# The line recurrences of a four-layer image kernel, run as two chains of two images each

## The chip, the cores and the metric

The kernel runs on all 8 cores of one Trainium2 chip. Each core takes 4 of the 32 images and runs the same program on them; the cores exchange nothing. The time of a run is the device time of the slowest core in microseconds (us). TensorE does the matrix products, VectorE and ScalarE elementwise work, GpSimd some more of it, and SyncE issues the transfers.

## What is computed

The reference adds four layers to the input, one after the other, each fed with a normalised copy of the running sum: a mix of 3x3 convolutions, a state-space block, a depthwise 5x5 convolution, and last four recurrences over the lines of the image. Only the last layer is touched here:

```python
def _scan_fwd(slices, w, b):
    def step(carry, s):
        new = s + relu(conv1d(carry, w, b))      # 9 taps, 32 channels to 32
        return (new, new)
...
rows = jnp.moveaxis(x, 2, 0)
rows = _scan_fwd(rows, w_d, b_d)     # 56 rows, downwards
rows = _scan_bwd(rows, w_u, b_u)     # upwards
cols = jnp.moveaxis(y, 3, 0)
cols = _scan_fwd(cols, w_r, b_r)     # the same over the columns
cols = _scan_bwd(cols, w_l, b_l)
```

So there are four passes over 56 lines. In each, a line is the old line plus the rectified 1-D convolution of the line just computed. The two forward passes have 55 steps and the two backward passes 54, 218 in all, and each step needs the one before it. The images are independent of each other.

## The kernel before

Until about 975 us the kernel does the first three layers and the last normalisation. The line passes run from there to 1176 us, and the output is turned and stored by 1190 us.

A line of a core is 32 channels x 56 pixels x 4 images. It is kept as 128 partitions x 56 elements: the partitions hold 4 neighbouring pixels x 32 channels (a "quarter" is 32 partitions, one pixel of the four), and along the free dimension lie 14 blocks of pixels (QB) with the 4 images (B) innermost. STEP is 56. The rows of an image lie in the buffer ROWS_T, the columns in COLS_T.

One step of a pass works like this. ScalarE has long before put the line plus the bias into BIASED (`add_bias`, L1882). TensorE puts this slice into the accumulator bank with a product by the identity (`put_slice`, L1794), then adds the convolution of the previous line (L1833): three bands (the block of four pixels itself, its left and its right neighbour), each as two products with 64 weight columns that write 64 of the 128 output partitions. The operands are float32, and each such product stands in the trace as two weight loads and two matmuls. VectorE then writes the maximum of the accumulator and the old line over the line (L1983), which is the same as adding the rectified value. Two semaphores hand the work over: `s_cv` counts finished convolutions (two increments a line, one for each 64-column product of the last band), `s_line` finished lines. Two banks of PSUM are used in turn, so that the slice of the next line can be put while VectorE reads.

The order of all this is written out by hand in the code of each engine; there is no scheduler. Behind each line TensorE runs one filler: a bf16 product of 128 weight columns and 448 moving columns of zeros into an unused bank (`keep_warm`, L1782).

Around the passes ScalarE has work of its own, in a fixed order: the biases of pass 0, 16 pieces that turn X3 back (L1889), the biases of pass 1, then four groups of pieces that turn ROWS_T into COLS_T (L1897) as soon as the lines of a group are there (after lines 15, 31, 47 and 54 of pass 1), the biases of passes 2 and 3, and in pass 3 the same four groups into OUT (L1909). VectorE turns half of the last group in either case (L1988, L1992). The bias of the first line of a pass waits for the last line but one of the pass before.

## Time and profile before

| | |
|---|---|
| median of 3 runs | 1189.8 us (1188.67 to 1189.88) |
| the profiled execution's own time | 1191.45 us |
| its span on the slowest core (core 4) | 1189.7 us |
| spans of the 8 cores | 1180.8 to 1189.7 us |
| mean granted TensorE clock of the cores | 0.851 to 0.861 |
| PE busy | 838.3 us, 70% |
| VectorE (DVE) busy | 853.6 us, 72% |
| ScalarE (ACT) busy | 775.6 us, 65% |

The shares of busy time are means over stages with different limits: VectorE works without a pause through the second layer and is idle for three quarters of the time in the line passes. Durations of matmuls contain the time through the array, so records of pipelined matmuls overlap, and a PE that is "busy" need not be at its peak. PE is TensorE's matmul records and PEld its weight loads. A bracket behind a row of the timeline gives the idle time of the engine just before it and what ended it.

### The profile page before, as it was taken

What the parts mean: (1) busy time and instruction counts of PE and PEld (TensorE: products, weight loads), DVE (VectorE), ACT (ScalarE), POOL (GpSimd) and SP (SyncE); (2) the same over time, 40 slices, a digit from 0 to 9 for tenths busy, and PEclk for the clock granted to TensorE, in tenths of its full rate; (3) what the DMA queues carried; (4) which work ended last, traced back from release to release, by engine and by line L of the source; (5) the groups of instructions that cost most, each with busy time, mean ns of one, the idle gap of its engine ahead of it and who ended that gap; (6) DMA issues with size and microseconds to landing.
All of it is one profiled execution on the core that took longest, in us unless ns stands there. A gap on an engine that the chain in (4) does not pass through costs nothing. (4 is left out here: it accounts for less than half of the span.)

```text
span 1189.7 us, 19234 instructions; the slowest of 8 cores (1180.8 to 1189.7 us)
## 1 busy us (share of the span) xinstructions
PE 838.3 (70%) x6726; PEld 354.5 (30%) x6733; DVE 853.6 (72%) x941; ACT 775.6 (65%) x1710; POOL 719.0 (60%) x466
## 2 busy tenths in 40 slices
PE   0998646656557666766766676566467889999995
PEld 0443211211112112211221221122112347776773
DVE  4253159899999999999999999999999562222222
ACT  1256668777776777787678678777765239646176
POOL 5100149999998898899889888988998400000001
PEclk9999758888777788888888888887778989999998
DMA  6800186766876666667666676776666000000001
GB/s 149 168 1 1 49 182 152 170 154 155 186 169 150 161 153 154 155 158 174 156 156 160 152 157 141 166 174 156 155 156 128 19 5 3 3 2 2 2 3 55
DMA packets 45300, 136.60 MB, mean 115 GB/s; under 512 B 12728, under 2 KB 18738, under 8 KB 44946
## 3 DMA queue, kind: packets, MB, share of 16 engines
q1 hardware_dynamic: 45202, 135.36, 50.2%
q8 instruction: 53, 0.87, 0.3%
q14 instruction: 45, 0.37, 0.1%
HBM read 107.81 MB, written 16.11 MB: 104 GB/s over the span
## 5 line engine op out<-in xcount | busy, mean ns | idle before, releaser
L703 POOL TENSOR_TENSOR a_arena<-a_arena 128x896 f32<-128x896 f32 x223 | 433.9, 1958 | 70.5 <-PE k_bank L861 32.9
L1157 DVE TENSOR_TENSOR_SCAN a_arena<-k_pair,a_arena 128x898 f32<-128x898 f32 x224 | 447.3, 2012 | 8.2 <-ACT k_pair L1038 7.8
L1038 ACT ACTIVATE k_pair<-a_arena,a_a_neg 128x448 f32<-128x448 f32 x448 | 264.8, 623 | 95.1 <-DVE a_arena L1157 88.4
L847 PE MATMUL k_bank<-a_B,a_sel 96*128 96x448 bf16 x224 | 95.4, 426 | 232.0 <-DVE a_arena L1143 174.0
L1143 DVE TENSOR_TENSOR a_arena<-k_bank,a_arena 128x896 f32<-128x896 f32 x140 | 150.9, 1078 | 44.4 <-PE k_bank L847 26.0
L1220 POOL TENSOR_TENSOR a_arena<-a_BS,a_arena 128x896 f32<-128x896 f32 x84 | 151.9, 1808 | 15.1 <-ACT a_BS L1012 6.7
L1775 POOL TENSOR_TENSOR d_OUT<-d_OUT,d_X3BC 128x896 f32<-128x896 f32 x3 | 6.3, 2084 | 221.0 <-ACT d_OUT L1909 221.0
L861 PE MATMUL k_bank<-a_arena,k_ksel 128*32 128x448 f32 x896 | 129.2, 658 | 1.6 <-DVE a_arena L703 1.6
L847 PEld LDWEIGHTS k_bank<-a_B,a_sel 96*128 96x128 bf16 x224 | 23.5, 105 | 321.0 <-DVE a_arena L1143 207.6
L1782 PE MATMUL k_bank<-d_warm 128*128 128x448 bf16 (+1 forms) x263 | 91.4, 375 | 0.3 <-issue 0.2
L247 PE MATMUL k_bank<-a_arena 96*128 96x448 f32 x168 | 69.4, 569 | 31.2 <-DMA a_arena<-a_arena 31.2
L1455 PE MATMUL k_bank<-k_X,k_w_d 64*64 64x208 f32 (+7 forms) x414 | 86.6, 386 | 0.0
L312 ACT ACTIVATE k_X<-a_XH 32x112 f32<-32x112 f32 x112 | 45.2, 404 | 57.1 <-DVE a_XH L357 54.5
L1983 DVE TENSOR_TENSOR d_ROWS_T<-k_pair,d_ROWS_T 128x56 f32<-128x56 f32 x109 | 23.6, 217 | 77.2 <-PE k_pair L1833 77.2
L1983 DVE TENSOR_TENSOR d_COLS_T<-k_pair,d_COLS_T 128x56 f32<-128x56 f32 x109 | 23.6, 217 | 76.8 <-PE k_pair L1833 76.8
L1012 ACT ACTIVATE a_BS<-k_bank 128x448 f32<-128x448 f32 x84 | 45.2, 539 | 47.5 <-PE k_bank L847 47.5
L1794 PE MATMUL k_pair<-d_BIASED,d_eye 128*64 128x56 f32 x872 | 63.4, 224 | 1.2 <-ACT d_BIASED L1882 1.2
L1833 PE MATMUL k_pair<-d_COLS_T,d_wr 128*64 128x52 f32 (+1 forms) x1308 | 60.9, 228 | 0.0
L1833 PE MATMUL k_pair<-d_ROWS_T,d_wr 128*64 128x52 f32 (+1 forms) x1308 | 60.9, 228 | 0.0
L797 PE MATMUL k_bank<-a_arena,a_w_dtp 128*128 128x448 f32 x56 | 51.8, 1028 | 6.4 <-DVE a_arena L1109 6.4
L352 DVE TENSOR_TENSOR a_arena<-k_bank,a_arena 128x448 f32<-128x448 f32 x28 | 17.4, 624 | 53.4 <-PE k_bank L247 53.4
L852 PE MATMUL k_bank<-a_arena,a_diag_d 128*128 128x448 f32 x56 | 29.1, 602 | 37.4 <-ACT k_XM L1002 37.4
(195 smaller groups left out, 1466.9 us busy)
## 6 DMA issues: line engine op xcount, KB each, us to landing
a_arena<-dd_scratch SPq DMA_DIRECT2D x112, 448.0 KB, 8.3
a_arena<-c_scratch SPq DMA_DIRECT2D x224, 224.0 KB, 5.9
dd_scratch<-a_arena SPq DMA_DIRECT2D x28, 448.0 KB, 2.5
a_arena<-a_XH SPq DMA_DIRECT2D x112, 56.0 KB, 8.1
a_arena<-a_arena SPq DMA_DIRECT2D x12, 232.0 KB, 12.1
a_arena<-a_arena SPq DMA_DIRECT2D x12, 174.0 KB, 15.1
a_arena<-cw_scratch SPq DMA_DIRECT2D x4, 392.0 KB, 8.0
c_scratch<-a_CR SPq DMA_DIRECT2D x28, 56.0 KB, 7.9
```

The costliest lines, as they stand in the source:

```text
L247: ins = nc.tensor.matmul(CV[u % 3][:, 0:CHW], wconv[:, kw, :], stv[:, i, c * ROWS:(c + 1) * ROWS, kw:kw + W], start=(kw == 0), stop=(kw == 2))
L703: eng.tensor_tensor(HC[:, gu % 4, :, :], HS[:, gu % UNITS_M, :, 1:], CS[:, g % C_SLOTS, gu % HALF_UNITS, :].unsqueeze(1).to_broadcast([P, ...
L847: nc.tensor.matmul(BK[:, 0:T], sel[:, u, :], B3[:, k % 2, :], start=True, stop=True).then_inc(s_bsp, 1)
L861: ins = nc.tensor.matmul(Y[C * q:C * (q + 1), 0:T], ssum[:, :], HC[:, gu % 4, q % DG, :], start=False, stop=(pair % NG == NG - 1))
L1038: ins = nc.scalar.activation(decays(gu, dg), DDB[:, k % 2, br * DG + dg, 0, :], ACT.Exp, scale=a_neg[:, a:a + 1])
L1143: nc.vector.tensor_tensor(DB[:, gu % DB_SLOTS, :, 1:], BK[:, 0:T].unsqueeze(1).to_broadcast([P, DG, T]), DDB[:, k % 2, br * DG:(br + 1) * ...
L1157: nc.vector.tensor_tensor_scan(h, pairs[gu % 2][:, DA_AT:DA_AT + DG * T1], b, 0.0, ALU.mult, ALU.add).then_inc(s_scan, 1)
L1220: nc.gpsimd.tensor_tensor(DB[:, gu % DB_SLOTS, :, 1:], row.unsqueeze(1).to_broadcast([P, DG, T]), DDB[:, k % 2, br * DG:(br + 1) * DG, 1, ...
L1455: ins = nc.tensor.matmul(to[:, :, w0 * B:w1 * B], w_d[src, t, dst], rhs[:, :, (w0 + band) * B:(w1 + band) * B], start=(n == 0), stop=(n == ...
L1782: nc.tensor.matmul(IDLE[:, 0:width], warm[:, 0:P], warm[:, 0:width], start=True, stop=True)
L1794: nc.tensor.matmul(CV[n % 2][m0:m0 + HALF_M, 0:STEP], eye[:, m0:m0 + HALF_M], BIASED[:, p % 2, at:at + STEP], start=True, stop=False)
L1833: ins = nc.tensor.matmul(CV[n % 2][m0:m0 + HALF_M, lo * B:hi * B], w, buf[:, at + (lo + band) * B:at + (hi + band) * B], start=False, stop ...
```

## The change

The four images of a line are taken as two chains, images 0 and 1 and images 2 and 3. Each chain has its own pair of PSUM banks and its own two semaphores. A helper `line` picks the chain's two of every four elements, so a product of a chain has 28 moving columns (26 for the neighbour bands) instead of 56 (52), in runs of two elements out of four. The products have 32 weight columns instead of 64, so there are four for a band, one for each quarter, and four increments of the chain's semaphore a line instead of two. VectorE takes each line in two operations of 28 elements. The filler behind each line is gone; the fillers ahead of pass 0 and ahead of pass 2 stay. ScalarE's waits for lines now name both chains' semaphores.

```diff
--- before.py
+++ after.py
-HALF_M = P // 2
...
-WARM_WIDTHS = (448,)
+CHAINS = 2
+CB = B // CHAINS
...
-        VA, CV, IDLE = bank[4], bank[5:7], bank[7]
+        VA, CV, IDLE = bank[4], (bank[5:7], bank[2:4]), bank[7]
...
-        s_cv = M.sem("line_conv_done")
-        s_line = M.sem("line_ready")
+        s_cv = [M.sem(f"line_conv_done{c}") for c in range(CHAINS)]
+        s_line = [M.sem(f"line_ready{c}") for c in range(CHAINS)]
...
+        def line(t, at, chain, lo=0, hi=QB):
+
+            return t[:, at + lo * B:at + hi * B].rearrange("p (w b) -> p w b", b=B)[:, :, CB * chain:CB * (chain + 1)]
+
+        def lines_ready(eng, n):
+            for ready in s_line:
+                eng.wait_ge(ready, n)
...
-                def put_slice(p, k):
-
-                    if p == 2 and k == 1:
+                def put_slice(p, k, chain):
+
+                    if p == 2 and k == 1 and chain == 0:
                         keep_warm(12)
...
                     pe.wait_ge(s_pre, n)
-                    for m0 in range(0, P, HALF_M):
-                        nc.tensor.matmul(CV[n % 2][m0:m0 + HALF_M, 0:STEP], eye[:, m0:m0 + HALF_M],
-                                         BIASED[:, p % 2, at:at + STEP], start=True, stop=False)
+                    for q in range(Q):
+                        nc.tensor.matmul(CV[chain][n % 2][quarter(q), 0:QB * CB], eye[:, quarter(q)],
+                                         line(BIASED[:, p % 2, :], at, chain), start=True, stop=False)
...
-                put_slice(0, 1)
+                for chain in range(CHAINS):
+                    put_slice(0, 1, chain)
                 for p, (buf, first, way, steps) in enumerate(PASSES):
                     for k in range(1, steps + 1):
                         n = BASE[p] + k
-                        if n > 1:
-                            pe.wait_ge(s_line, n - 1)
                         at = (first + (k - 1) * way) * STEP
-                        for band, lo, hi in ((0, 0, QB), (-1, 1, QB), (1, 0, QB - 1)):
-
-                            for m0 in range(0, P, HALF_M):
-                                w = wr[:, p, (Q - Q * band) * C + m0:(Q - Q * band) * C + m0 + HALF_M]
-                                ins = nc.tensor.matmul(CV[n % 2][m0:m0 + HALF_M, lo * B:hi * B], w,
-                                                       buf[:, at + (lo + band) * B:at + (hi + band) * B],
-                                                       start=False, stop=(band == 1))
-                                if band == 1:
-                                    ins.then_inc(s_cv, 1)
-                        if k < steps:
-                            put_slice(p, k + 1)
-                        elif p < 3:
-                            put_slice(p + 1, 1)
-                        for width in WARM_WIDTHS:
-                            keep_warm(1, width)
+                        for chain in range(CHAINS):
+                            if n > 1:
+                                pe.wait_ge(s_line[chain], n - 1)
+                            for band, lo, hi in ((0, 0, QB), (-1, 1, QB), (1, 0, QB - 1)):
+
+                                for q in range(Q):
+                                    w = wr[:, p, (Q - Q * band + q) * C:(Q - Q * band + q + 1) * C]
+                                    ins = nc.tensor.matmul(CV[chain][n % 2][quarter(q), lo * CB:hi * CB], w,
+                                                           line(buf, at, chain, lo + band, hi + band),
+                                                           start=False, stop=(band == 1))
+                                    if band == 1:
+                                        ins.then_inc(s_cv[chain], 1)
+                            if k < steps:
+                                put_slice(p, k + 1, chain)
+                        if k == steps and p < 3:
+                            for chain in range(CHAINS):
+                                put_slice(p + 1, 1, chain)
...
-                act.wait_ge(s_line, BASE[1] - 1)
+                lines_ready(act, BASE[1] - 1)
...
-                        row = buf[:, at:at + STEP]
                         n = BASE[p] + k
-                        v.wait_ge(s_cv, P // HALF_M * n)
-
-                        nc.vector.tensor_tensor(row, CV[n % 2][:, 0:STEP], row, ALU.max).then_inc(s_line, 1)
+                        for chain in range(CHAINS):
+                            row = line(buf, at, chain)
+                            v.wait_ge(s_cv[chain], Q * n)
+
+                            nc.vector.tensor_tensor(row, CV[chain][n % 2][:, 0:QB * CB].rearrange("p (w b) -> p w b", b=CB),
+                                                    row, ALU.max).then_inc(s_line[chain], 1)
```

On TensorE in the middle of pass 0 there stand before, in a row (L1794 puts a slice, L1833 is the convolution, L1782 the filler; the names after MATMUL are the bank written, the moving operand and the weights):

```order
L1833 MATMUL k_pair<-d_ROWS_T,d_wr 64x56 [waits d_line_ready]
L1833 MATMUL k_pair<-d_ROWS_T,d_wr 64x56
L1833 MATMUL k_pair<-d_ROWS_T,d_wr 64x52 x4
L1794 MATMUL k_pair<-d_BIASED,d_eye 64x56 [waits d_bias_added]
L1794 MATMUL k_pair<-d_BIASED,d_eye 64x56
L1782 MATMUL k_bank<-d_warm 128x448
```

and now in the same place (L1843 is the convolution, L1802 puts a slice):

```order
L1843 MATMUL k_pair<-d_ROWS_T,d_wr 32x28 [waits d_line_ready0]
L1843 MATMUL k_pair<-d_ROWS_T,d_wr 32x28 x3
L1843 MATMUL k_pair<-d_ROWS_T,d_wr 32x26 x8
L1802 MATMUL k_pair<-d_BIASED,d_eye 32x28 [waits d_bias_added]
L1802 MATMUL k_pair<-d_BIASED,d_eye 32x28 x3
L1843 MATMUL k_bank<-d_ROWS_T,d_wr 32x28 [waits d_line_ready1]
L1843 MATMUL k_bank<-d_ROWS_T,d_wr 32x28 x3
L1843 MATMUL k_bank<-d_ROWS_T,d_wr 32x26 x8
L1802 MATMUL k_pair<-d_BIASED,d_eye 32x28 [waits d_bias_added]
L1802 MATMUL k_pair<-d_BIASED,d_eye 32x28 x3
```

A line was 8 products and a filler behind one wait for VectorE; it is now 32 products behind two waits, one for each chain, 16 products each.

On VectorE one operation for each line becomes two (L1993), each with the wait for its own chain:

```order
L1993 TENSOR_TENSOR d_ROWS_T<-k_pair,d_ROWS_T 128x14x2 [waits d_line_conv_done0]
L1993 TENSOR_TENSOR d_ROWS_T<-k_bank,d_ROWS_T 128x14x2 [waits d_line_conv_done1]
L1993 TENSOR_TENSOR d_ROWS_T<-k_pair,d_ROWS_T 128x14x2 [waits d_line_conv_done0]
L1993 TENSOR_TENSOR d_ROWS_T<-k_pair,d_ROWS_T 128x14x2 [waits d_line_conv_done1]
```

The two chains stand in turn on both engines, chain 0 first.

## Rows read from the trace of the kernel before

**Rows 1.** The page's 40 slices: clock, transfers.

```profile
PE   0998646656557666766766676566467889999995
DVE  4253159899999999999999999999999562222222
PEclk9999758888777788888888888887778989999998
```

**Rows 2.** Busy time by stretch: two ahead of the passes, then the four passes.

```profile
900.00:920.00 20.00, 13.84 (x84) 4.30 (x76) 18.89 (x14) 12.99 (x31) 17.18 (x10) 0.83 0.60 130
940.00:960.00 20.00, 18.63 (x91) 8.12 (x91) 16.02 (x25) 4.11 (x9) 8.08 (x4) 0.83 0.14 34
975.00:1024.00 49.00, 49.00 (x926) 34.84 (x927) 11.70 (x54) 40.06 (x70) 0.00 (x0) 1.00 0.01 3
1024.00:1074.00 50.00, 49.84 (x933) 35.41 (x933) 12.31 (x57) 31.23 (x103) 0.00 (x0) 1.00 0.01 2
```

**Rows 3.** VectorE's line operation in passes 0 and 1: durations, starts.

```profile
L1983 DVE TENSOR_TENSOR d_ROWS_T<-k_pair,d_ROWS_T x109: 215/217/218, 975.7 to 1073.3; 128x56 f32<-128x56 f32 x109
```

**Rows 4.** One line in order of time (start, busy, engine, what).

```profile
1001.26 0.43 PEld L1833 LDWEIGHTS k_pair<-d_ROWS_T,d_wr 128*64 128x64 f32 x12 [0.20 <-DVE d_ROWS_T L1983]
1001.26 0.56 PE L1833 MATMUL k_pair<-d_ROWS_T,d_wr 128*64 128x56 f32 x12
1001.65 0.29 PE L1794 MATMUL k_pair<-d_BIASED,d_eye 128*64 128x56 f32 x4
1001.88 0.36 PE L1782 MATMUL k_bank<-d_warm 128*128 128x448 bf16 x1
1001.90 0.22 DVE L1983 TENSOR_TENSOR d_ROWS_T<-k_pair,d_ROWS_T 128x56 f32<-128x56 f32 x1 [0.69 <-PE k_pair L1833]
1002.17 0.43 PEld L1833 LDWEIGHTS k_pair<-d_ROWS_T,d_wr 128*64 128x64 f32 x12 [0.20 <-DVE d_ROWS_T L1983]
```

**Rows 5.** Durations of one matmul by line (ns, least/median/most).

```profile
L1833 PE MATMUL k_pair<-d_ROWS_T,d_wr x1308: 218/222/263, 975.0 to 1073.0; 128*64 128x52 f32 x125, 128*64 128x56 f32 x62
L1804 PE MATMUL k_pair<-d_mv,k_ksel x16: 172/194/216, 944.2 to 968.6; 128*32 128x4 f32 x16
L832 PE MATMUL k_bank<-a_TEMPS,a_w_out x224: 357/379/396, 200.3 to 933.5; 128*32 128x112 f32 x112
L861 PE MATMUL k_bank<-a_arena,k_ksel x896: 536/563/956, 179.8 to 932.0; 128*32 128x448 f32 x180
```

**Rows 6.** Products of 32 weight columns at 944 us, and VectorE behind them.

```profile
944.21 0.24 PE L1804 MATMUL k_pair<-d_mv,k_ksel 128*32 128x4 f32 x8 [1.32 <-DVE d_mv L1917]
944.21 0.16 PEld L1804 LDWEIGHTS k_pair<-d_mv,k_ksel 128*32 128x32 f32 x8 [1.78 <-DVE d_mv L1917]
944.68 0.16 DVE L1920 SCALAR_TENSOR_TENSOR d_dif<-k_pair,d_mv 128x4 f32<-128x4 f32 x1 [0.52 <-PE k_pair L1804]
```

**Rows 7.** VectorE's shapes from 930 us on, grouped.

```profile
L1940 DVE SCALAR_TENSOR_TENSOR d_X<-k_XM,d_rstd,d_X 128x140 f32<-128x140 f32 x4 | 1.6, 454 | 0.0
L1923 DVE TENSOR_TENSOR d_sqd<-d_dif 128x4 f32<-128x4 f32 x2 | 0.3, 164 | 0.1
```

**Rows 8.** ScalarE around the ends of passes 0, 1 and 3.

```profile
1011.78 3.49 ACT L1889 ACTIVATE d_X3BC<-d_X,d_bias_d 32x784 f32<-32x784 f32 x2
1023.84 12.64 ACT L1882 ACTIVATE d_BIASED<-d_ROWS_T,d_rb 128x56 f32<-128x56 f32 x54 [8.56 <-DVE d_ROWS_T L1983]
1038.33 6.56 ACT L1897 ACTIVATE d_COLS_T<-d_ROWS_T 32x224 f32<-32x224 f32 x16 [1.85 <-DVE d_ROWS_T L1983]
1067.25 9.10 ACT L1897 ACTIVATE d_COLS_T<-d_ROWS_T 32x224 f32<-32x224 f32 x24 [7.90 <-DVE d_ROWS_T L1983]
1169.64 13.42 ACT L1909 ACTIVATE d_OUT<-d_COLS_T 32x224 f32<-32x224 f32 x24 [4.33 <-DVE d_COLS_T L1983]
```

**Rows 9.** The queues from 980 to 1070 us, and a weight transfer.

```profile
q8 instruction: 14, 0.23, 1.0%
...
d_wr<-in_wr SPq DMA_DIRECT2D x16, 36.0 KB, 1.8
```

**Rows 10.** L861 at either clock: timeline and the clock of its stretch.

```profile
432.32 0.96 PE L861 MATMUL k_bank<-a_arena,k_ksel 128*32 128x448 f32 x8
432.30:433.30 1.00, 1.00 (x10) 0.20 (x9) 1.00 (x1) 0.91 (x2) 1.00 (x2) 1.00 0.86 173
441.26 1.72 PE L861 MATMUL k_bank<-a_arena,k_ksel 128*32 128x448 f32 x8
440.00:444.00 4.00, 3.23 (x11) 0.96 (x12) 4.00 (x4) 1.76 (x4) 2.68 (x3) 0.50 0.30 117
```

More of the change, by code:

```diff
@@ L1893, in _ @@
                 for group in TURN_GROUPS:
-                    act.wait_ge(s_line, group_lines(1, group))
+                    lines_ready(act, group_lines(1, group))
                     for i, j in (PIECES if group != TURN_GROUPS[-1] else PIECES[HALF_PIECES:]):
@@ L1901, in _ @@
                     add_bias(2, k)
-                act.wait_ge(s_line, BASE[3] - 1)
+                lines_ready(act, BASE[3] - 1)
                 for k in range(1, PASSES[3][3] + 1):
@@ L1905, in _ @@
                 for group in TURN_GROUPS:
-                    act.wait_ge(s_line, group_lines(3, group))
+                    lines_ready(act, group_lines(3, group))
                     for i, b in (PIECES if group != TURN_GROUPS[-1] else PIECES[HALF_PIECES:]):
@@ L1978, in _ @@
                         at = (first + k * way) * STEP
-                        row = buf[:, at:at + STEP]
                         n = BASE[p] + k
-                        v.wait_ge(s_cv, P // HALF_M * n)
-                        nc.vector.tensor_tensor(row, CV[n % 2][:, 0:STEP], row, ALU.max).then_inc(s_line, 1)
+                        for chain in range(CHAINS):
[3 more added lines that the diff above has]
+                                                    row, ALU.max).then_inc(s_line[chain], 1)
                     if p == 1:
-                        v.wait_ge(s_line, BASE[2])
+                        lines_ready(v, BASE[2])
                         for i, j in PIECES[:HALF_PIECES]:
@@ L1988, in _ @@
                             nc.vector.tensor_copy(to, src).then_inc(s_turn2, 1)
-                v.wait_ge(s_line, BASE[4])
+                lines_ready(v, BASE[4])
                 for i, b in PIECES[:HALF_PIECES]:
```

## The prediction, made before the changed kernel ran

> **What bounds the kernel now.** I read the page's 40 slices first [rows 1]: VectorE is full until slice 31 and down to 2 tenths in the last seven, where PE shows 9. That is where the change works. The busy table by stretch [rows 2] says the same of a pass: PE busy all of its time, VectorE a quarter, clock 1.00. A PE that is busy all the time looks like the bound, but these records contain the time through the array. So the one view that decides is the timeline of one line [rows 4]. There the weight loads of the convolution start at 1001.26 after 0.20 idle that VectorE ended, VectorE starts at 1001.90 after 0.69 idle that PE ended, and the next convolution starts at 1002.17. Each waits for the other: a closed loop of one line. VectorE's line operations start 108 lines apart from 975.7 to 1073.3, so the loop takes 0.904 us [rows 3]; 218 of them make 197 us of the span.
>
> The loop of a line falls into four parts [rows 4, 5]. First, from the first to the last matmul start of the convolution: 0.56 busy less the 0.22 of one matmul, 0.34. Second, from there to VectorE's start: 0.64 - 0.34 = 0.30. Third, VectorE 0.22. Fourth, from its end to TensorE 0.05. The sum is 0.91, rounding aside the 0.904. The putting of the slice (from 1001.65) and the filler (from 1001.88) lie beside the second and third part. The filler's record ends at 1002.24, after the next convolution has begun, and still that convolution starts 0.05 after VectorE's end; I take the filler as hidden.
>
> **The loop after the change.** Two chains go round at once, and each chain's loop has the same four parts with other sizes.
>
> First part. In the convolution before there are six rounds of two tiles, since a float32 product is two passes and there are three bands. The slice's first matmul starts 0.39 after the convolution's first, and a first step of 0.10 leaves 0.29/5 = 0.058 for a round [rows 4]. Now it is six rounds of four tiles of 32 weight columns and 26 to 28 moving ones. For the first two rounds there is a row: eight matmuls with 32 weight columns are busy 0.24 and one takes 0.17, so the last starts 0.07 after the first [rows 5, 6]. The other four rounds are not shown at this size. Below, the four loads of a second round follow those of the first by 0.16 - 0.11 = 0.05, half of which is waiting, so a round costs at least 0.03. Above, it costs what a round costs now or a little more, 0.06. I take 0.04, as half the weight columns and half the moving columns lie nearer to the lower end. First part: 0.07 + 4 x 0.04 = 0.23 (0.19 to 0.31).
>
> The moving columns speak for the upper end. They are now picked two out of four elements. L832 reads one out of four: its 112 columns take 0.379, while the contiguous 448 of L861 take 0.536 and 4 columns 0.172 [rows 5]. So a contiguous column costs 0.36/448 = 0.8 ns and a picked one 0.21/112 = 1.8 ns. At 1.8, 28 columns are 50 ns and a round is 0.06; at 0.8, they are 23 ns and hidden behind the loads. The Trainium skill, SBUF — State Buffer, under Door 1, says SBUF is read in lines of 16 bytes and full speed needs at least two hits in each line. L832 has one hit a line and pays double, which agrees; the new operand has two, and by that rule it pays nothing.
>
> Second part. One matmul is shorter by 26 columns at 1 ns (222 against 172 ns for 52 and 4 columns [rows 5]), 0.03. Against that, four tiles must finish and increment the semaphore where there were two. At 944 us, VectorE starts 0.47 after the first of L1804's matmuls [rows 6], 0.40 after the last, for 4 columns; brought to 52 columns that is 0.45 against 0.30 now. Its wait differs, so 0.15 is the upper bound of the extra cost, and 0 the lower. I take the middle, 0.07: 0.30 - 0.03 + 0.07 = 0.34 (0.27 to 0.42). The Trainium skill, TensorE: Matmul & The Clock Gate, under The cost: per-tile semaphore tail, has increments of concurrent tiles serialise at 26.3 ns each and 4.7 ns a tile; two more of both would be 0.06, and with it the loop is 0.81 instead of 0.82.
>
> Third part. 56 elements take 217 ns and 4 elements 164 [rows 3, 7], 1.0 ns each, so 28 take 0.19. Above stands L1940, which reads picked elements and takes 454 ns for 140, 2.1 ns each: 0.21. I take 0.20. Fourth part: 0.05 as now.
>
> Loop of a chain: 0.23 + 0.34 + 0.20 + 0.05 = 0.82 us (0.70 to 0.99).
>
> **Do two chains fit?** TensorE must do eight rounds for each chain: 0.07 + 6 x 0.04 and 0.04 until the next can start, 0.35, twice 0.70 a line. This is under 0.82, so the loop still decides; with rounds of 0.06 it is 2 x 0.49 = 0.98, and then TensorE decides. VectorE needs 2 x 0.20. ScalarE adds a bias in 0.23 (12.64 for 54 [rows 8]) and stays ahead. The removed filler was hidden and gives nothing.
>
> **Lines that gain nothing.** After line 47 of pass 1 ScalarE turns 24 pieces in 9.10 us, and only then is there a bias for pass 2 (1067.25 to 1076.35 [rows 8]). The 7 lines left take 6.3 now, so this end does not move. In pass 3 it is 13.42 after line 47, likewise up to the end of the kernel. That leaves 218 - 14 = 204 lines. The other places keep up: the last X3 piece ends at 1015.3, and line 54 of pass 0 would come at 975 + 54 x 0.82 = 1019; the 12.64 of biases in pass 1 fit before line 15 at 16 x 0.82 = 13.1.
>
> **Sum.** 204 x (0.904 - 0.82) = 17.1 us. The profiled execution took 1191.45 for a span of 1189.7; the sum makes 1174.3 of it. The median of the runs shown, 1189.8, is 1.65 below the profiled one, so I predict 1172 to 1173; I say 1172.5. The ends of the loop give 204 x 0.20 = 41 us faster (less some 3, since the X3 pieces would then be late) and 204 x 0.09 = 18 slower.
>
> **Rivals.**
> A, instruction supply (ends slower). A line is now 34 records of loads and matmuls, and will be 128. From 980 to 1070 us the instruction queue q8 moved 14 packets, 0.23 MB: 16 KB every 6.4 us [rows 9], 7.1 lines each, so 241 records of 64 bytes or so. At 128 records a line one packet is wanted every 2.0 lines, each 1.64 us. A packet itself takes 1.0% x 16 x 90/14 = 1.03 us. If the next is asked for only when a page has been used up, its latency comes on top; the 36 KB transfer takes 1.8 us from issue to landing [rows 9]. Whether several are under way at once no row shows. The mechanism decides from a turnaround of 1.64 us on; at 1.8 a line takes 0.90, at 2.8 (1.03 + 1.8) 1.4. Taking 2.4: 218 x (1.2 - 0.904) = 65 us slower, 1254. Against it: within a burst sixteen records start in under 0.1 us [rows 6]. The Trainium skill, Runtime: NRT & Kernel Launch, under Instruction fetch mechanics, tells of blocks of 16 KiB that are refilled one by one while the sequencer runs; the packets agree in size.
>
> B, the clock. With the fillers the passes hold 1.00, that is 2.4 GHz, while stretches with PE busy 13.84 and even 18.63 of 20 us have 0.83, a mix of both levels [rows 2]. In the new line matmuls stream 16 rounds of 23 ns, 0.37 of 0.82 us; before it was 8 of 45 and the filler's 0.19, 0.55 of 0.90. If the clock falls to 1.2 GHz, eight matmuls of L861 take 1.72 instead of 0.96 [rows 10]: the second round starts 0.35 later and a matmul takes 0.4 longer, both from 448 columns at double price. For 28 columns a round then is 0.06 and a matmul 0.04 to 0.06 longer: a loop of 0.96 and 0.98 of TensorE, so 204 x 0.07 = 14 slower, 1204.
>
> C, the upper ends hold (picked columns at 1.8 ns): TensorE takes 0.92 to 0.98 a line, 3 to 15 us slower, 1196.
>
> D, the hand-over eats nearly all: 0.90 a line, 1189.
>
> **How the numbers follow.** Forecast with its smaller and larger gains 0.56; A 0.20; B 0.11; C 0.07; D 0.06. The range reaches from 1157 (loop 0.74) to 1222, which takes in B, C, D and the mild half of A, and leaves some 2 in 10 out. For the forecast alone it is 1157 to 1184. A measurement tells 0.2%, 2.4 us, from no change. Faster: the forecast and a part of D, 0.58; same 0.06; slower 0.36.
>
> **What would show it.** Each step right: VectorE's line operations of one chain start about 0.82 apart, each about 0.20 long; from the first matmul of a chain's convolution to its last start 0.23; VectorE starts 0.34 after that; 0.05 to TensorE; the clock 1.00 in the passes; after line 47 of passes 1 and 3 the same 9.1 and 13.4 us. A shows as PE idle put down to issue within a convolution, and q8 packets without a pause. B shows in the clock column. C shows as rounds of 0.06 with chains waiting on TensorE. The prediction fails if a line takes more than 0.904 by any of these.

## The result, and the profile after

The changed kernel is slower: 1380.35 us (1378.76 to 1384.16) against 1189.84 us (1188.67 to 1200.69) before, ratio 1.158, 95% interval 1.154 to 1.162. The forecast was 1172.5, the range 1157 to 1222. Both were missed.

The page of the kernel after: its span, the 40 slices, the shares of the chain that ended last, and the largest convolution group of passes 0 and 1.

```profile
span 1379.2 us, 39963 instructions; the slowest of 8 cores (1370.7 to 1379.2 us)
PE   0998367666756765676666674677555556556553
DVE  2252298999999899999999989986222212212122
PEclk9999577678987888788877888799655555555555
PE 16%; issue 12%; DVE 2%; ACT 1%; ACTq 0%; DVEq 0%
L1843 PE MATMUL k_pair<-d_ROWS_T,d_wr 128*32 128x26 f32 (+1 forms) x3936 | 81.6, 233 | 85.9 <-issue 85.9
```

A slice is now 34.5 us, before 29.7, so the passes begin in slice 29 here and in slice 33 of [rows 1]. The time is lost in the slices where VectorE shows 1 or 2, which are the line passes. There PE shows 5 and 6 where it showed 9, the clock shows 5 where it showed 9, and TensorE is idle with "issue" as the reason: it waited for nothing that the profile shows. Two suspects stand in one picture, the clock and the supply of instructions.

VectorE's line operations of the kernel after, those of one bank that only chain 1 writes, with their first and last start.

```profile
L1993 DVE TENSOR_TENSOR d_ROWS_T<-k_bank,d_ROWS_T x54: 186/189/190, 975.8 to 1167.7; 128x28 f32<-128x28 f32 x54
```

These are the even lines 2 to 108, so a line takes 191.9/106 = 1.81 us, where it took 0.904 [rows 3]. Over 218 lines 0.90 more each makes 196 us; the spans differ by 189.5. Some 6 come back at the ends: ScalarE's 24 output pieces of 13.42 us in one block [rows 8] are now done in parts behind the slow lines, and the last stretch is short:

```profile
1357.13 10.08 ACT L1918 ACTIVATE d_OUT<-d_COLS_T 32x224 f32<-32x224 f32 x16 [18.27 <-DVE d_COLS_T L1993]
1369.29 3.34 ACT L1918 ACTIVATE d_OUT<-d_COLS_T 32x112 f32<-32x112 f32 x8 [2.09 <-DVE d_COLS_T L1993]
```

These two timeline rows of the kernel after show ScalarE waiting 18.27 and 2.09 us for lines before its last two groups.

Next, the timeline of the kernel after over two lines (start, busy, engine, what; in brackets the idle time before and what ended it), ScalarE left out.

```profile
1006.88 0.42 PEld L1843 LDWEIGHTS k_pair<-d_ROWS_T,d_wr 128*32 128x32 f32 x24 [1.85 <-issue]
1006.88 0.54 PE L1843 MATMUL k_pair<-d_ROWS_T,d_wr 128*32 128x28 f32 x24 [1.72 <-issue]
...
1007.57 0.19 DVE L1993 TENSOR_TENSOR d_ROWS_T<-k_pair,d_ROWS_T 128x28 f32<-128x28 f32 x1 [2.19 <-PE k_pair L1843]
...
1007.99 0.19 DVE L1993 TENSOR_TENSOR d_ROWS_T<-k_bank,d_ROWS_T 128x28 f32<-128x28 f32 x1 [0.24 <-PE k_bank L1843]
...
1008.49 0.19 DVE L1993 TENSOR_TENSOR d_ROWS_T<-k_pair,d_ROWS_T 128x28 f32<-128x28 f32 x1 [0.31 <-PE k_pair L1843]
...
1008.92 0.19 DVE L1993 TENSOR_TENSOR d_ROWS_T<-k_pair,d_ROWS_T 128x28 f32<-128x28 f32 x1 [0.24 <-PE k_pair L1843]
1010.61 0.42 PEld L1843 LDWEIGHTS k_pair<-d_ROWS_T,d_wr 128*32 128x32 f32 x24 [1.85 <-issue]
```

The two chains alternate as planned, and between 1007.57 and 1008.49 chain 0 goes round in 0.92 us. Then nothing starts for 1.7 us, although VectorE's last operation ended at 1009.11 and TensorE resumes only at 1010.61. Between the ends of two such pauses stand four turns of 32 matmuls and 32 loads: 256 records, two whole lines. In other places the pause falls in the middle of a turn, again after 256.

Last, the stretch 980 to 1080 us of the kernel after, busy time by engine with record counts, and the clock:

```profile
980.00:1080.00 100.00, 55.60 (x3548) 52.14 (x3552) 20.73 (x110) 44.20 (x91) 0.00 (x0) 0.51 0.02 5
```

and the instruction queue in the same stretch (packets, MB, share):

```profile
q8 instruction: 28, 0.46, 1.9%
```

Twenty-eight packets for 7100 records is one for 254, and one every 3.57 us, where it was one every 6.4 [rows 9]. A packet holds 16 KB, 64 bytes a record. It is under way for only 1.9% x 16 x 100/28 = 1.09 us of the 3.57. The transfer view of 1004 to 1012 us, 40 slices of 0.2 us, shows three of them, in the slices that begin at 1004.2, 1008.0 and 1011.6 (a packet is entered whole in the slice in which it starts):

```profile
DMA  0300000000000000000020000000000000000030
```

TensorE had resumed at 1003.15, 1006.88 and 1010.61. So a packet starts 1.0 to 1.3 us after a pause has ended, takes 1.1, and some 1.2 to 1.5 us after it has landed the next pause ends: 3.6 in sum. They come one at a time, and most of the turnaround is not the transfer. A packet starts while TensorE is still running instructions that it has, so the turnaround lies beside that work, and a pause is only what is left of the 3.6 us.

This gives the supply theory: above a certain rate TensorE gets 256 records per 3.6 us, 14 ns a record, and a line of 128 records takes 1.8 us. Its rivals were the clock (0.51 in place of 1.00 makes the line long) and the shape (two chains, or four small tiles, cost something of their own).

### The profile page after: what moved, and what is told of

Same layout as the page of the kernel before. It is cut to its first block and busy times, and to the rows that moved or that the text cites. A ratio compares the mean times of both kernels' runs of the same rounds, so it can differ in the third digit from the quotient of the medians.

```text
span 1379.2 us, 39963 instructions; the slowest of 8 cores (1370.7 to 1379.2 us)
## 1 busy us (share of the span) xinstructions
PE 867.9 (63%) x16979; PEld 423.3 (31%) x16979; DVE 878.8 (64%) x1159; ACT 774.7 (56%) x1710; POOL 719.2 (52%) x466
## 5 line engine op out<-in xcount | busy, mean ns | idle before, releaser
L1843 PE MATMUL k_pair<-d_COLS_T,d_wr 128*32 128x26 f32 (+1 forms) x3912 | 94.0, 234 | 83.7 <-issue 83.7
L1843 PE MATMUL k_pair<-d_ROWS_T,d_wr 128*32 128x26 f32 (+1 forms) x3936 | 81.6, 233 | 85.9 <-issue 85.9
L861 PE MATMUL k_bank<-a_arena,k_ksel 128*32 128x448 f32 x896 | 131.7, 670 | 2.0 <-DVE a_arena L703 1.6
L1993 DVE TENSOR_TENSOR d_ROWS_T<-k_pair,d_ROWS_T 128x28 f32<-128x28 f32 x164 | 30.9, 188 | 143.3 <-PE k_pair L1843 143.2
L1993 DVE TENSOR_TENSOR d_COLS_T<-k_pair,d_COLS_T 128x28 f32<-128x28 f32 x163 | 30.7, 188 | 141.0 <-PE k_pair L1843 141.0
L847 PEld LDWEIGHTS k_bank<-a_B,a_sel 96*128 96x128 bf16 x224 | 23.7, 106 | 309.6 <-DVE a_arena L1143 191.9
L1802 PE MATMUL k_pair<-d_BIASED,d_eye 128*32 128x28 f32 x2616 | 104.3, 232 | 1.1 <-ACT d_BIASED L1891 1.1
L1843 PEld LDWEIGHTS k_pair<-d_COLS_T,d_wr 128*32 128x32 f32 x3912 | 77.1, 151 | 90.3 <-issue 90.2
L1843 PEld LDWEIGHTS k_pair<-d_ROWS_T,d_wr 128*32 128x32 f32 x3936 | 67.2, 149 | 92.9 <-issue 92.6
L1455 PE MATMUL k_bank<-k_X,k_w_d 64*64 64x208 f32 (+7 forms) x414 | 83.8, 377 | 0.0
L1802 PEld LDWEIGHTS k_pair<-d_BIASED,d_eye 128*32 128x32 f32 x2616 | 78.8, 154 | 2.2 <-issue 1.4
L1891 ACT ACTIVATE d_BIASED<-d_COLS_T,d_rb 128x56 f32<-128x56 f32 x109 | 25.5, 327 | 86.1 <-DVE d_COLS_T L1993 86.1
```

The costliest lines, as they stand in the source:

```text
L847: nc.tensor.matmul(BK[:, 0:T], sel[:, u, :], B3[:, k % 2, :], start=True, stop=True).then_inc(s_bsp, 1)
L861: ins = nc.tensor.matmul(Y[C * q:C * (q + 1), 0:T], ssum[:, :], HC[:, gu % 4, q % DG, :], start=False, stop=(pair % NG == NG - 1))
L1455: ins = nc.tensor.matmul(to[:, :, w0 * B:w1 * B], w_d[src, t, dst], rhs[:, :, (w0 + band) * B:(w1 + band) * B], start=(n == 0), stop=(n == ...
L1802: nc.tensor.matmul(CV[chain][n % 2][quarter(q), 0:QB * CB], eye[:, quarter(q)], line(BIASED[:, p % 2, :], at, chain), start=True, stop=False)
L1843: ins = nc.tensor.matmul(CV[chain][n % 2][quarter(q), lo * CB:hi * CB], w, line(buf, at, chain, lo + band, hi + band), start=False, stop=( ...
L1993: nc.vector.tensor_tensor(row, CV[chain][n % 2][:, 0:QB * CB].rearrange("p (w b) -> p w b", b=CB), row, ALU.max).then_inc(s_line[chain], 1)
```

## The experiments

Each kernel's "records" are matmuls and weight loads of TensorE in a line; a float32 product makes four.

**e1 and e2: more instructions, little work.** The kernel before with 14 or 47 tiny products behind each filler, which makes 62 and 128 records a line.

```diff
+                def small(n):
+                    for i in range(n):
+                        nc.tensor.matmul(IDLE[quarter(i % Q), 0:4], warm[:, 0:C], warm[:, 0:4], start=True, stop=True)
...
+                        small(14)       # e2: small(47)
```

> The kernel before, with 14 tiny products (32 weight columns, 4 moving ones, zeros, into the unused bank) behind each line's filler. Records of a line go from 34 to 62. Supply theory: in the changed kernel 256 records take 3.6 us, 14.1 ns each, so 62 records need 0.87 us, less than the loop of 0.904: nothing changes, 1189 to 1192 us. A theory in which every additional record costs its share (14 ns on the path) gives 28 x 0.014 x 218 = 86 us more. The clock theory expects 1.00 in the passes and no change either.

> The same with 47 tiny products behind each line, so 128 records a line, as many as in the changed kernel, while the chain, the 64-column products and the filler are those of before. Supply theory: 1.80 us a line, 218 x 0.90 = 196 us more, about 1386 us, with TensorE idle for almost 2 us after every 256 records wherever that falls, and an instruction packet every 3.6 us. If the two chains, the picked columns or the 32-column products of the changed kernel are the cause, this one stays within 30 us of before (47 tiny products in four tiles need some 0.3 us of TensorE, which lies beside VectorE's work).

Measured: 1230.0 us, ratio 1.034 (1.030 to 1.038), and 1416.0, ratio 1.190 (1.187 to 1.193). The supply theory had said 1189 to 1192 for e1 and some 1386 for e2; both came out 30 to 40 us longer. The totals still invite the reading "supply". The timeline of e1 (14 tiny products) takes it back.

```profile
1001.18 0.36 PE L1782 MATMUL k_bank<-d_warm 128*128 128x448 bf16 x1
1001.20 0.22 DVE L1989 TENSOR_TENSOR d_ROWS_T<-k_pair,d_ROWS_T 128x56 f32<-128x56 f32 x1 [0.87 <-PE k_pair L1838]
1001.47 0.26 PE L1787 MATMUL k_bank<-d_warm 128*32 128x4 bf16 x14
1001.66 0.56 PE L1838 MATMUL k_pair<-d_ROWS_T,d_wr 128*64 128x56 f32 x12
```

The tiny products start 0.29 after the filler and take 0.19 until the convolution can start, 0.24 after VectorE has ended instead of 0.05. There is no pause: TensorE's own work was put on the path. In e2 a line is even, 1.97 us, at a clock of 0.57. So the addition was not cheap, and neither run tells supply from work. A dose of instructions must come without work on the path; e7 does that. e3 gives back the clock alone, and in e4 the loop and the supply promise different times.

**e3: the clock given back.** The kernel after with the filler of 448 columns behind each chain's turn, 132 records a line.

```diff
                             if k < steps:
                                 put_slice(p, k + 1, chain)
+                            keep_warm(1, 448)
```

> The changed kernel with a filler of 448 moving columns put back behind each chain's line (132 records a line). Clock theory (the fillers' removal let the clock fall to 0.5 and that costs the time): the clock goes back up and most of the 190 us is won back, 1170 to 1220 us. Supply theory: four more records a line, 1.86 us, about 1394 us, and the idle stretches of almost 2 us stay, so that the clock may stay low too.

Measured: 1403.1 us, ratio 1.179 (1.171 to 1.187). The stretch 980 to 1080 us of e3:

```profile
980.00:1080.00 100.00, 79.51 (x3538) 50.67 (x3536) 19.87 (x106) 40.53 (x72) 0.00 (x0) 0.98 0.02 5
```

The clock is back at 0.98, nearly always the higher of its two levels, and TensorE still handles 7074 records in 100 us against 7100. The clock theory falls: at full clock the line is no shorter. Even lines of chain 1 start 199.6 us apart over 106, 1.88 a line, 14.3 ns a record.

**e7 and e6: one chain, small tiles.** The kernel before with 32 weight columns and no filler (e6, 64 records), and the same with 16 products of 4 float32 columns added (e7, 128 records).

```diff
-                    for m0 in range(0, P, HALF_M):
-                        nc.tensor.matmul(CV[n % 2][m0:m0 + HALF_M, 0:STEP], eye[:, m0:m0 + HALF_M],
+                    for m0 in range(0, P, C):
+                        nc.tensor.matmul(CV[n % 2][m0:m0 + C, 0:STEP], eye[:, m0:m0 + C],
...                                      # the same for the bands
-                        for width in WARM_WIDTHS:
-                            keep_warm(1, width)
+                        for i in range(4):                          # e7 only
+                            for q in range(Q):
+                                nc.tensor.matmul(IDLE[quarter(q), 0:4], eye[:, quarter(q)], eye[:, 0:4], start=True, stop=True)
```

> The kernel before, one chain, with 32 weight columns and four tiles, no fillers in the lines: 64 records a line, four increments. Supply theory (3.6 us for 256 records): 0.90 us, so the loop decides. The loop: rounds of about 0.057 as before (56 moving columns), 0.34 + 0.30 + 0.08 for two more increments + 0.22 + 0.05 = 0.98 us, 1206 us; if the clock falls without fillers a little more. If 32-column tiles themselves are what cost the time in the changed kernel, it is far above 1250.

> The same with 16 tiny float32 products (32 weight columns in four tiles, 4 moving columns, into the unused bank) behind each line's slice: 128 records a line in one chain. They need some 8 rounds of 0.03, 0.26 us of TensorE, beside VectorE's part of the loop, and change no tile shape. Supply theory: 128 x 14.1 ns = 1.80 us a line, 1386 us, packets every 3.6 us, an idle stretch of 1.6 to 2 us once in 256 records. Without a supply limit it stays within 15 us of the kernel without the tiny products.

Measured: e6 1210.0 us, ratio 1.013 (1.005 to 1.021); e7 1385.6, ratio 1.160 (1.151 to 1.170). The timeline of e7, where one chain alone shows the pause:

```profile
1007.20 0.22 DVE L1984 TENSOR_TENSOR d_ROWS_T<-k_pair,d_ROWS_T 128x56 f32<-128x56 f32 x1 [0.96 <-PE k_pair L1833]
1007.46 0.20 PEld L1833 LDWEIGHTS k_pair<-d_ROWS_T,d_wr 128*32 128x32 f32 x8
1009.02 0.37 PEld L1833 LDWEIGHTS k_pair<-d_ROWS_T,d_wr 128*32 128x32 f32 x16 [1.36 <-issue]
```

The line operations of e7:

```profile
L1984 DVE TENSOR_TENSOR d_ROWS_T<-k_pair,d_ROWS_T x109: 216/217/218, 975.1 to 1173.4; 128x56 f32<-128x56 f32 x109
```

The pause falls between the eighth and ninth load of a convolution, where no semaphore is waited for. The line is 198.3/108 = 1.84 us, 14.3 ns a record, with one chain and another mix of work than after. The added products do not lengthen the loop itself: a line of e7 without a pause takes 1.18 us (VectorE starts at 1006.02 and 1007.20), and so does a line of e6 at the same granted clock of 0.50 (1031.14 and 1032.32). The shape theory falls: it is the number of records. e6 also prices the clock where no pause hides it. Its line operations in passes 0 and 1, then 2 and 3:

```profile
L1981 DVE TENSOR_TENSOR d_ROWS_T<-k_pair,d_ROWS_T x109: 216/217/218, 973.1 to 1092.4; 128x56 f32<-128x56 f32 x109
L1981 DVE TENSOR_TENSOR d_COLS_T<-k_pair,d_COLS_T x109: 216/216/217, 1096.4 to 1194.6; 128x56 f32<-128x56 f32 x109
```

and two stretches of it by busy time and clock:

```profile
980.00:1080.00 100.00, 77.27 (x2891) 59.37 (x2883) 19.52 (x90) 57.52 (x123) 0.00 (x0) 0.60 0.01 4
1100.00:1190.00 90.00, 59.93 (x3173) 44.80 (x3172) 21.40 (x99) 41.85 (x124) 4.18 (x2) 1.00 0.02 5
```

With the clock at 0.60 on average a line took 119.3/108 = 1.10 us, with 1.00 it took 98.2/108 = 0.91, hardly more than before. This is the slowest core. Cores 2 and 4 of the same execution were granted 1.00 in the stretch from 980 to 1080, and their spans are 1186.0 and 1183.9 us against its 1208.3. So the 20 us or so that this kernel lost are 108 x 0.2, the price of the clock in two of the four passes of its slowest core.

**e4: fewer records, the rest as after.** The kernel after without the left and right neighbour bands (they are left out of the sum), which makes 64 records a line.

```diff
-                            for band, lo, hi in ((0, 0, QB), (-1, 1, QB), (1, 0, QB - 1)):
+                            for band, lo, hi in ((0, 0, QB),):
```

> The changed kernel with the middle band alone: both neighbour bands of the convolution are left out, so each chain's line is 8 products and not 16, 64 records a line. The loop of a chain is shorter by four rounds of 0.032 than the 0.79 seen in the first lines of the changed kernel, 0.66 us. Supply theory: 64 x 14.1 = 0.90 us a line, about 1189 us, TensorE mostly waiting for instructions. If only the loop decides: 0.66, 1189.8 - 204 x 0.24 = 1140 us.

Measured: 1191.0 us, ratio 0.999 (0.996 to 1.002). The timeline of e4, VectorE's rows and the load that ends the pause:

```profile
1006.60 0.42 DVE L1993 TENSOR_TENSOR d_ROWS_T<-k_pair,d_ROWS_T 128x28 f32<-128x28 f32 x2 [0.29 <-PE k_pair L1843]
1007.32 0.19 DVE L1993 TENSOR_TENSOR d_ROWS_T<-k_pair,d_ROWS_T 128x28 f32<-128x28 f32 x1 [0.29 <-PE k_pair L1843]
1007.56 0.19 DVE L1993 TENSOR_TENSOR d_ROWS_T<-k_bank,d_ROWS_T 128x28 f32<-128x28 f32 x1
1008.15 0.20 PEld L1843 LDWEIGHTS k_pair<-d_ROWS_T,d_wr 128*32 128x32 f32 x8 [0.76 <-DVE d_ROWS_T L1993]
```

The even lines of chain 1 in e4:

```profile
L1993 DVE TENSOR_TENSOR d_ROWS_T<-k_bank,d_ROWS_T x54: 186/188/191, 980.4 to 1075.0; 128x28 f32<-128x28 f32 x54
```

A chain goes round in 0.72 us (1006.60 to 1007.32), even at the clock of 0.52 that the stretch has, and still the line is 94.6/106 = 0.89: every four lines, 256 records, a pause. The profile puts this one down to VectorE, since a wait stood in the queue, but VectorE's operation for that chain had ended at 1007.51. This was the sharpest of the tests: half the products of the kernel after gone, the loop of a chain down to 0.72, and the time is that of before to 1 us.

**e5: two chains, 64 weight columns.** The kernel after with the old tiles, 64 records a line.

```diff
-                                for q in range(Q):
-                                    w = wr[:, p, (Q - Q * band + q) * C:(Q - Q * band + q + 1) * C]
+                                for m0 in range(0, P, HALF_M):
+                                    w = wr[:, p, (Q - Q * band) * C + m0:(Q - Q * band) * C + m0 + HALF_M]
```

> The changed kernel with 64 weight columns and two tiles instead of 32 and four, no fillers: 64 records a line, two increments a chain. Supply theory: 64 x 14.1 ns = 0.90 us a line, about 1190 us, with packets every 3.6 us and little idle time. The loop alone, if nothing else held it, would be 0.34 + 0.27 + 0.19 + 0.05 = 0.85 us, 1179 us. If two chains or the picked columns were the cause, it stays far above 1250 us.

Measured: 1198.7 us, ratio 1.007 (1.005 to 1.009). The supply theory had said about 1190. The stretch of e5 from 980 to 1080:

```profile
980.00:1080.00 100.00, 99.71 (x3323) 97.87 (x3320) 40.83 (x216) 68.17 (x157) 0.00 (x0) 1.00 0.02 5
```

The weight loads are busy 97.87 of 100 us. A round of two tiles of 64 columns costs 0.058 with 28 moving columns as with 56 before, so a line of 16 rounds is 0.93; VectorE's even lines of chain 1, 976.9 to 1076.3, make 99.4/106 = 0.94. Here TensorE's rounds are a little longer than the supply's 0.90 and decide. Splitting the images halves nothing that these rounds are made of.

| kernel | records a line | line, us | ns a record | clock | pauses |
|---|---|---|---|---|---|
| after | 128 | 1.81 | 14.1 | 0.51 | yes |
| e3, after + fillers | 132 | 1.88 | 14.3 | 0.98 | yes |
| e7, one chain + 16 tiny | 128 | 1.84 | 14.3 | 0.50 | yes |
| e4, after, one band | 64 | 0.89 | 13.9 | 0.52 | yes |
| e5, two chains of 64 | 64 | 0.94 | 14.7 | 1.00 | no, loads full |
| before | 34 | 0.904 | 26.6 | 1.00 | no |

In the four kernels with pauses the pauses differ and the sum does not. From 1000 to 1020 us TensorE's weight loads stand still for 1.57 to 1.85 us each time in after, for 1.36 to 1.63 in e7, 0.76 to 1.04 in e4 and 0.65 to 1.35 in e3, and always 256 records lie between two pauses, 3.6 to 3.7 us from one pause to the next on average (256 x 13.9 to 14.3 ns). So the time follows neither the work in between nor the clock.

**f1: what one increment is worth.** The kernel before with one increment a line instead of two:

```diff
-                                if band == 1:
+                                if band == 1 and m0:
                                     ins.then_inc(s_cv, 1)
```

> The kernel before, where only the last product of a line increments the semaphore (one increment instead of two). In the trace of before, the two increments land 0.042 us apart although the matmuls end 0.006 apart. If they serialise, each line is 0.042 shorter, 204 x 0.042 = 8.6 us: 1181.2 us. If the increments cost nothing of their own, no change.

Measured: 1190.0 us, ratio 0.998 (0.995 to 1.001), where 1181 was expected. The timeline of f1:

```profile
1040.61 0.56 PE L1833 MATMUL k_pair<-d_ROWS_T,d_wr 128*64 128x56 f32 x12
1041.21 0.22 DVE L1983 TENSOR_TENSOR d_ROWS_T<-k_pair,d_ROWS_T 128x56 f32<-128x56 f32 x1 [0.69 <-PE k_pair L1833]
1041.21 0.36 PE L1782 MATMUL k_bank<-d_warm 128*128 128x448 bf16 x1
1041.51 0.56 PE L1833 MATMUL k_pair<-d_ROWS_T,d_wr 128*64 128x56 f32 x12
```

VectorE starts 0.60 after the convolution (0.64 in [rows 4]), but the next convolution starts 0.30 after VectorE where it was 0.27. TensorE's queue, with the filler of 448 columns at its end, was also 0.904 long: two limits at the same value, and taking one away moves nothing.

**f4 and f5: the filler shortened too.** f1 with a shorter filler.

```diff
-WARM_WIDTHS = (448,)
+WARM_WIDTHS = (384,)      # f5: (320,)
```

> The kernel before with one increment a line and the filler cut from 448 to 384 columns (27 ns at 2.4 GHz). If the filler holds the line at 0.903 once the increment is gone, the line becomes 0.88 us, 1185 us, provided that the clock stays at 1.00 in the passes. If the filler is not on the path, 1190 us.

> The kernel before with one increment a line (on the last product of the convolution) and a filler of 320 moving columns instead of 448. With one increment and 448 columns the line stayed at 0.904 us: VectorE started 0.61 after the convolution (0.64 before), but the next convolution started 0.30 after VectorE instead of 0.27. With 384 columns the line is 0.877 (0.60 and 0.27). Theory L (the loop between TensorE and VectorE is closed at 0.877, the filler no longer touches it): line 0.877, 218 lines as with 384 columns, 1186 to 1187 us, ratio to before as there, 0.995 to 0.997. Theory Q (TensorE's own queue still sets the line, each 64 columns of filler being worth 0.027 us): line 0.85, 218 x 0.027 = 5.9 us less, 1181 us. Rival W (a shorter filler lets the granted clock of the passes fall below 1.00): rounds of the convolution grow, the line is over 0.88 and the time over 1188 us.

Measured: f4 1186.6 us, ratio 0.997 (0.993 to 1.001); f5 1186.0, ratio 0.9945 (0.992 to 0.997). The line operations of f5:

```profile
L1983 DVE TENSOR_TENSOR d_ROWS_T<-k_pair,d_ROWS_T x109: 216/217/218, 977.2 to 1071.9; 128x56 f32<-128x56 f32 x109
```

One line in the timeline of f5:

```profile
1040.36 0.22 DVE L1983 TENSOR_TENSOR d_ROWS_T<-k_pair,d_ROWS_T 128x56 f32<-128x56 f32 x1 [0.66 <-PE k_pair L1833]
1040.63 0.56 PE L1833 MATMUL k_pair<-d_ROWS_T,d_wr 128*64 128x56 f32 x12
1041.24 0.22 DVE L1983 TENSOR_TENSOR d_ROWS_T<-k_pair,d_ROWS_T 128x56 f32<-128x56 f32 x1 [0.66 <-PE k_pair L1833]
```

The line is 94.7/108 = 0.877 in f5 and the same in f4, 0.61 and 0.27. From 384 to 320 nothing moves, so theory L holds and Q falls: the closed loop is the only limit again. 204 to 218 lines x 0.027 = 5.5 to 5.9 us is what the line promises; against the kernel before measured beside it (1192.7) f5 gains 6.7, against the 1189.8 of the first measurement 3.8. f5 beats both kernels, the one before by 0.55% (0.3 to 0.8); the interval of f4 still holds 1. The shorter filler without the other cut was not run.

**f2 and f3: the putting of the slice taken out.** VectorE adds the biased line itself, max(accumulator, -bias) + (line + bias), so that TensorE has no product by the identity; one increment. f2 has two chains of 64 columns (48 records), f3 one chain with the filler (26).

```diff
-                        nc.vector.tensor_tensor(row, CV[n % 2][:, 0:STEP], row, ALU.max).then_inc(s_line, 1)
+                        v.wait_ge(s_pre, n)
+                        nc.vector.scalar_tensor_tensor(row, CV[n % 2][:, 0:STEP], nrb[:, p:p + 1],
+                                                       BIASED[:, p % 2, at:at + STEP], ALU.max, ALU.add).then_inc(s_line, 1)
```

> Two chains with 64 weight columns in two tiles, one increment a chain, no fillers in the lines, and no putting of slices: VectorE computes max(convolution, -bias) + (line + bias) in one scalar_tensor_tensor from the accumulator and the biased line. 48 records a line: supply theory needs 0.68 us and drops out. TensorE: two times 6 rounds of 0.058 and a first step longer by 0.04, 0.78 us. Loop of a chain: 0.34 + 0.30 - 0.03 - 0.04 + 0.19 + 0.05 = 0.81. So 0.81 a line at clock 1.00, 1189.8 - 204 x 0.09 = 1171 us; with the clock at 0.5 matmuls end some 0.05 later, 0.86, 1181 us. If every scheme of two chains loses by its own (not by its records), it is over 1190.

> One chain as before with the filler of 448 columns, but no putting of slices (the same scalar_tensor_tensor on VectorE) and one increment a line: 26 records a line. The run with one increment alone kept its line at 0.903 us: VectorE started 0.03 earlier and the next convolution 0.03 later after it. If TensorE's own queue of convolution, slice and filler holds the line there, taking the slices away frees it and the line falls to 0.903 - 0.04 = 0.86 us, 1181 us. If the increment never cost anything, it stays at 0.903, 1190 us.

Measured: f2 1188.5 us, ratio 0.997 (0.993 to 1.001); f3 1198.6, ratio 1.006 (1.004 to 1.009). Both expectations were too low. The line operations of f3 and of f2 (the second row is f2's even lines of chain 1) show why:

```profile
L1978 DVE SCALAR_TENSOR_TENSOR d_ROWS_T<-k_pair,d_nrb,d_BIASED x109: 275/276/278, 979.5 to 1080.8; 128x56 f32<-128x56 f32 x109
```

```profile
L1988 DVE SCALAR_TENSOR_TENSOR d_ROWS_T<-k_bank,d_nrb,d_BIASED x54: 246/248/249, 976.0 to 1070.0; 128x28 f32<-128x28 f32 x54
```

In f3 VectorE's operation takes 276 ns instead of 217, and the line is 101.3/108 = 0.938, which is the 0.877 of f5 and these 0.059; the slice that was removed had lain beside the loop and gave nothing. In f2 the line is 94.0/106 = 0.887 for 12 rounds, 0.074 a round where e5 had 0.058. The timeline of f2 shows what adds to the rounds (the loads of chain 1, VectorE for chain 0, the loads from chain 0's on, VectorE for chain 1):

```profile
1041.06 0.43 PEld L1839 LDWEIGHTS k_bank<-d_ROWS_T,d_wr 128*64 128x64 f32 x12
1041.29 0.25 DVE L1988 SCALAR_TENSOR_TENSOR d_ROWS_T<-k_pair,d_nrb,d_BIASED 128x28 f32<-128x28 f32 x1 [0.29 <-PE k_pair L1839]
1041.59 1.32 PEld L1839 LDWEIGHTS k_pair<-d_ROWS_T,d_wr 128*64 128x64 f32 x36
1041.64 0.25 DVE L1988 SCALAR_TENSOR_TENSOR d_ROWS_T<-k_bank,d_nrb,d_BIASED 128x28 f32<-128x28 f32 x1
```

VectorE starts 0.58 after a chain's loads, takes 0.25, and the chain's next loads start 0.05 after its end (1041.54 to 1041.59). These make 0.88, so a chain's own loop decides. TensorE, whose loads of chain 1 ended at 1041.49, stands idle for 0.10 just before.

## Why the prediction was wrong

The step that failed is instruction supply. The forecast's sum put it at nothing: a line was the longer of a chain's loop, 0.82, and TensorE's rounds, 0.70. Where it stood, in rival A, it was too small in its size and so in its chance. Its mechanism was described as it happened (a turnaround that decides the line once 128 records are wanted faster than it allows), and one of its two signs came, idle put down to issue within a convolution. The other, q8 packets without a pause, did not: a packet is under way for 1.09 of every 3.57 us. I took the turnaround from the packet's 1.03 us and the 1.8 us of a weight transfer from issue to landing [rows 9], 2.8 at most, and forecast with 2.4. It measured 3.57: a line of 1.81 instead of the 1.2 of the rival and the 0.82 of the forecast, and 190 us lost instead of 65. The upper bound was no bound, since the landing of a transfer is not the whole way round; what sits between landing and the first new instruction, 1.2 to 1.5 us, stands in no row of before. In [rows 9] the demand was one packet per 6.4 us, which only proves a turnaround under 6.4; that was the bound that the trace gave, and from 1.64 on the mechanism decides. Of the interval from 1.64 to 6.4 nearly all is slower than before. A chance of 0.20 did not follow from that, and neither did a range that ended at 1222.

The same failure stands in "Do two chains fit?": it counted TensorE's rounds and VectorE's operations, and not the 128 records. The argument against A, sixteen records in under 0.1 us [rows 6], spoke of a burst within one page of 16 KB and said nothing of a sustained rate.

Point by point, the other steps. The first lines of the kernel after, at a clock of 1.00 and before the first pause, test them:

```profile
974.63 0.49 DVE L1993 TENSOR_TENSOR d_ROWS_T<-k_pair,d_ROWS_T 128x28 f32<-128x28 f32 x2 [2.91 <-PE k_pair L1843]
975.42 0.19 DVE L1993 TENSOR_TENSOR d_ROWS_T<-k_pair,d_ROWS_T 128x28 f32<-128x28 f32 x1 [0.30 <-PE k_pair L1843]
975.66 0.39 PE L1843 MATMUL k_pair<-d_ROWS_T,d_wr 128*32 128x28 f32 x24
976.21 0.19 DVE L1993 TENSOR_TENSOR d_ROWS_T<-k_pair,d_ROWS_T 128x28 f32<-128x28 f32 x1 [0.23 <-PE k_pair L1843]
```

and their clock, the last but two number:

```profile
973.50:975.50 2.00, 1.60 (x141) 1.53 (x142) 0.46 (x3) 2.00 (x9) 0.00 (x0) 1.00 0.00 0
```

- The loop of a chain, forecast 0.82, is 0.79 (974.63, 975.42, 976.21). First part: 24 matmuls busy 0.39, less one of 0.19, 0.20 against 0.23. VectorE starts 0.55 after the convolution, so the second part is 0.35 against 0.34. VectorE 0.189 against 0.20. The hand-over is 0.05.
- Rival C, that picked columns cost 1.8 ns, did not happen: 0.20/6 makes 0.033 a round. The rule of the Trainium skill that I had named (SBUF — State Buffer, Door 1) agrees with that.
- Rival B, the clock, happened too: 1.00 in the first lines, 0.51 later, that is nearly all at 1.2 GHz, once TensorE's loads stood still for 1.57 to 1.85 of every 3.6 us. In the kernel after it costs nearly nothing, since e3 gives the clock back and gains nothing; in e6, without such pauses, it costs some 20 us.
- "The removed filler was hidden and gives nothing" was true of its removal, and hid something: f1 shows that TensorE's queue was as long as the loop. Calling it hidden from one gap of 0.05 missed that there was no slack.
- "Lines that gain nothing": the tails of 9.1 and 13.4 us did not stay, since the lines became slow enough for ScalarE to keep up. The step was not tested with faster lines.
- The price of two more increments, taken as 0.07 out of 0 to 0.15, was about right: one less brings VectorE 0.03 to 0.04 sooner (f1, f5). The Trainium skill, TensorE: Matmul & The Clock Gate, under The cost: per-tile semaphore tail, has 26.3 ns for each; the runs show a little more.

The Trainium skill, Runtime: NRT & Kernel Launch, under Instruction fetch mechanics, says blocks of 16 KiB are fetched while the current one runs and calls the crossing mostly hidden. In before that holds. In after the trace agrees with the first, since a packet starts while TensorE is still running, and disagrees with the second, with 1.57 to 1.85 us of pause for each block.

What stays open: what the turnaround consists of besides the 1.1 us of the packet, and whether the 3.6 us depend on where the instructions lie in memory. No run separates these.

## What to carry to other kernels

Count TensorE's records before cutting products smaller: a float32 product is four, and once the stream wants more than 256 of them in 3.6 us, 14 ns each, as here, the supply decides, and cheaper products gain nothing. Where only the upper demand of a supply is seen (a packet every 6.4 us), the bound on its turnaround is that number, and the chance of the rival has to follow from it. A unit that is "hidden" needs its slack measured: here a filler was exactly as long as the loop, and two small cuts together gave what neither the one cut nor the large change did.

## What the runs showed of the hardware

- TensorE's instructions came 256 at a time, one packet in flight, at 3.6 us each at best, in every kernel that wanted more than that; the packet itself takes 1.1 us. The pause is what the work in between leaves of it: 1.57 to 1.85 us in after, 0.65 to 1.35 in e3. It appears as idle put down to "issue", in the middle of a run of products.
- Where a semaphore wait stands first behind such a pause, the profile can put the idle down to it, as in e4: 0.76 us to a VectorE operation that ended 0.64 before.
- A round of four tiles of 32 float32 weight columns costs 0.033 us at a clock of 1.00 with 28 moving columns; one of two tiles of 64 costs 0.058 with 28 as with 56.
- Tiny products of another shape behind a bf16 filler start 0.29 after it and delay what follows by 0.19 (e1); they are no free way to add instructions.
